# Five zero matmuls behind the first query projection taken out of TensorE's order

**Profile.** One profiled execution on the slowest core, in us unless ns is written; L12 is line 12 of the kernel. 1 busy time (PEld: TensorE's weight loads), 2 busy tenths in 40 slices (PEclk: granted clock), 3 DMA queues, 4 the chain that ended last, 5 costly groups with the idle time before them and its releaser, 6 DMA issues.

```text
span 128.0 us, 3522 instructions; the slowest of 8 cores (127.1 to 128.0 us)
## 1 busy us (share of the span) xinstructions
PE 119.4 (93%) x1370; PEld 80.2 (63%) x1370; DVE 93.3 (73%) x204; ACT 77.4 (60%) x143; POOL 22.5 (18%) x47
## 2 busy tenths in 40 slices
PE   6999988989989989999999999999999978999991
PEld 4279746546555545569689775665465434899970
DVE  2246999999879899399776299959995793385621
ACT  4346987671894686757963618668488687424210
POOL 8937300200010004062152003000101100010000
PEclk9999999999999999999999999999999999999999
DMA  3799999999407200003400000360260520000011
GB/s 87 176 95 163 177 203 230 328 303 197 164 4 122 47 0 5 0 5 38 75 5 0 0 0 0 55 116 5 35 129 5 82 46 0 5 3 0 0 41 41
DMA packets 4519, 9.56 MB, mean 75 GB/s; under 512 B 660, under 2 KB 2454, under 8 KB 4504
## 3 DMA queue, kind: packets, MB, share of 16 engines
q0 software_dynamic: 1296, 4.26, 22.1%
q1 hardware_dynamic: 3064, 4.82, 12.5%
q10 hardware_dynamic: 144, 0.27, 0.8%
HBM read 13.34 MB, written 0.26 MB: 106 GB/s over the span
## 4 chain that ended last, share of the span: by engine, by line
PE 65%; DVE 18%; issue 9%; ACT 3%; DMA 2%; POOL 0%; SPq 0%; ACTq 0%; DVEq 0%
PE psum L456 48%; PE od L456 16%; DVE mx L890 7%; DMA mrow<-in_mrow 2%; DVE xn L817 2%; DVE recip L915 1%; ACT masks L415 1%; DVE masks L411 1%; DVE mxw L905 1%; ACT L776 1%; DVE mxw L907 1%; DVE x L963 1%; DVE stat L800 1%; DVE qh L821 1%; PE psum L631 0%
## 5 line engine op out<-in xcount | busy, mean ns | idle before, releaser
L890 DVE TENSOR_REDUCE mx<-psum 128x4 f32<-128x1024 f32 x24 | 28.8, 1221 | 5.9 <-PE psum L456 5.9
L758 ACT ACTIVATE P<-psum 128x1024 f32<-128x1024 f32 x24 | 23.6, 1024 | 11.4 <-PE psum L456 11.1
L456 PE MATMUL psum<-masks,table 128*32 128x512 bf16 (+2 forms) x432 | 24.4, 360 | 1.4 <-issue 0.9
L415 ACT ACTIVATE masks<-idx,relu_bias 128x2048 bf16<-128x2048 bf16 (+2 forms) x9 | 16.5, 1835 | 5.1 <-PE psum L456 5.1
L411 DVE TENSOR_SCALAR masks<-idx,tables 128x2048 bf16<-128x2048 bf16 (+2 forms) x27 | 17.9, 696 | 0.0
L456 PEld LDWEIGHTS psum<-masks,table 128*32 128x32 bf16 x432 | 10.4, 96 | 10.4 <-issue 3.0
L456 PE MATMUL od<-P,V 128*32 128x256 f32 x192 | 12.8, 384 | 0.0
L456 PE MATMUL od<-P,ones 128*32 128x256 f32 x192 | 12.6, 380 | 0.0
L992 POOL DMA_DIRECT2D idx<-in_indices x9 | 5.3, 587 | 40.3 <-ACT masks L415 31.6
L999 POOL TENSOR_TENSOR rstd<-rstd,mhalf 128x1 f32<-128x1 f32 x8 | 4.9, 614 | 39.3 <-DVE rstd L804 39.3
L456 PE MATMUL psum<-KT,QT 26*128 26x256 f32 (+1 forms) x96 | 10.6, 319 | 1.1 <-issue 0.4
(11 more groups left out here) (137 smaller groups left out, 197.8 us busy)
## 6 DMA issues: line engine op xcount, KB each, us to landing
idx<-in_indices POOLq DMA_DIRECT2D x6, 512.0 KB, 7.2
w<-in_L_ffn_w SPq DMA_DIRECT2D x2, 1024.0 KB, 18.3
k_raw<-in_k SPq DMA_DIRECT2D x2, 512.0 KB, 15.1
idx<-in_indices POOLq DMA_DIRECT2D x2, 352.0 KB, 11.3
V<-in_v SPq DMA_DIRECT2D x1, 512.0 KB, 15.4
idx<-in_indices POOLq DMA_DIRECT2D x1, 384.0 KB, 5.3
later<-in_later SPq DMA_DIRECT2D x1, 325.0 KB, 19.5
first<-in_first ACTq DMA_DIRECT2D x1, 261.0 KB, 3.5
```

What stands on the lines that cost most here:

```text
L415: engine.activation(to, source, ACT.Relu, bias=relu_bias[:, j:j + 1], scale=(-1.0, 1.0)[j]).then_inc(index_masks_ready["act"], 1)
L456: return nc.tensor.matmul(o, l, r, start=start, stop=stop, skip_group_check=True)
L758: nc.scalar.activation(P[:, slot:slot + PAIR, :, :].rearrange("p u s t -> p u (s t)"), score_banks(name, b, k), ACT.Exp, scale=L.scale).th ...
L890: nc.vector.tensor_reduce(mx[i][:, b, :, PAIR * k:PAIR * k + PAIR].rearrange("p s u -> p u s"), score_banks(name, b, k).rearrange("p u (s ...
```

**Old kernel.**

- time, median of 3 (lowest, highest): 129.81 us (129.45, 129.91)
- the profiled execution's own time: 130.15 us
- its span, slowest core: 128.0 us (all cores 127.1 to 128.0)
- TensorE matmuls busy: 119.4 us, 93%, 1370 matmuls
- VectorE busy: 93.3 us, 73%
- ScalarE busy: 77.4 us, 60%
- GpSimd busy: 22.5 us, 18%
- chain that ended last: TensorE 65%, VectorE 18%, issue 9%, ScalarE 3%, DMA 2%

**Reference program.**

```python
x = x + jnp.tanh(g_xattn[0]) * _L0_xattn_ref(_layernorm(x, axis=-1), ctx_2048, mask, mask, Wq, bq, Wk, bk, Wv, bv)  # 16 heads of 8
x = x + jnp.tanh(g_ffn[0]) * _L0_ffn_ref(_layernorm(x, axis=-1), w_r, b_r, w1, b1, w2, b2)   # top half of the tokens, gelu
x = x + jnp.tanh(g_xattn[1]) * _L1_xattn_ref(_layernorm(x, axis=-1), ctx_2048, ctx_2048, gamma)  # 8 heads of 16
x = x + jnp.tanh(g_ffn[1]) * _L1_ffn_ref(_layernorm(x, axis=-1), lut, gate_idx, up_idx, down_idx)  # weights = lut[idx], silu
```

```python
q = jnp.einsum('oc,bct->bot', Wq, target) + bq[None, :, None]
k = jnp.einsum('oc,bcs->bos', Wk, source) + bk[None, :, None]
v = jnp.einsum('oc,bcs->bos', Wv, source) + bv[None, :, None]
dot = jnp.einsum('bhdt,bhds->bhts', q, k) / math.sqrt(HEAD_DIM)   # per head
dot = mask * dot - (1.0 - mask) * NEG
amap = jax.nn.softmax(dot, axis=-1) * mask
out = jnp.einsum('bhts,bhds->bhdt', amap, v)
```

**Patch.** The steps `fill.7` to `fill.11` leave TensorE's list. With each go one weight load and one matmul of 256 bf16 columns, and its wait for its bank; the next user of the bank then waits for the readers of the user before the fill. Fills 0 to 6 and all `warm` steps stay, and no other engine's list changes.

```diff
-        selk0.0.0.6 selk0.0.1.4 fill.7.0.5 selk0.1.0.1 selq0.0.0.6 selq0.0.1.5 projq.1.0.0 max0.0.0.2 fill.8.0.6 selk0.1.1.1 max0.0.1.4 lut.0.0.6
-        fill.9.0.1 warm.13.0 max0.0.2.2 fill.10.0.5 fill.11.0.1 turn0.0.0.5 selq0.1.0.4 selq0.1.1.0 max0.0.3.2 exp0.0.0.4 lut.0.1.6 lut.0.2.6
+        selk0.0.0.6 selk0.0.1.4 selk0.1.0.1 selq0.0.0.6 selq0.0.1.5 projq.1.0.0 max0.0.0.2 selk0.1.1.1 max0.0.1.4 lut.0.0.6
+        warm.13.0 max0.0.2.2 turn0.0.0.5 selq0.1.0.4 selq0.1.1.0 max0.0.3.2 exp0.0.0.4 lut.0.1.6 lut.0.2.6
```

**Estimate beforehand.** VectorE was taken to set the pace behind the first query projection; 0 us from the fills on the path plus 0 us from the bank waits gave 129.8 us, no change, range 129.2 to 131.0 us.

**Outcome.** Change in run time: +0.75%.

The changed kernel takes 131.0 us (130.11 to 131.7, 10 executions), the kernel before 129.86 us (129.45 to 133.22, 10 executions). The ratio is 1.0075, with a 95% interval from 1.0049 to 1.0102: slower by about 1 us, and beyond what the measurement leaves open.

The account below looks back on a forecast made before the run.

Parts of the forecast that it names:

- VectorE sets the pace: Behind the first query projection VectorE, not TensorE, bounds: busy 2.93 of 3.00 us from 17.00, 3.93 of 4.00 from 20.00.
- the bank waits: Waits for a free bank in front of the five zero matmuls; their removal was forecast to gain 0 us.
- idle about 0.9 us before the turn matmul: Without fills 10 and 11, TensorE was forecast to idle this long before the first turn matmul at 19.82 us.
- one chance in five: Chance given to TensorE's clock falling back to the slow pace behind the first turn matmul, for 132 us.
- the chain's 4.62 us of TensorE work: TensorE work on the chain behind 21.43 us; at the slow pace about half of it would be added.
- The work that was taken out: Five zero matmuls of 256 columns, fills 7 to 11; forecast as 0 us gained on the path.
- the 0.3 us of the prediction: Time in TensorE's order that fills 7, 8 and 9 were said to take, not on the path.
- Score pair 1: Starts at 16.66 us; might start about 0.2 us earlier, but VectorE reads it only at about 18.1 us.

**Why the prediction was wrong.**

**What it said.** No change, 129.8 us: the five matmuls stand in waits of TensorE while VectorE sets the pace, so taking them out removes nothing from the path; and TensorE's clock would probably hold without them. Measured were 131.0 us, the upper end of the range that was given, and a ratio of 1.0075 (1.0049 to 1.0102).

**The main cause.** Without the five zero matmuls the clock of TensorE falls on some cores from 2.4 GHz to 1.2 GHz, in the traces mostly around the first turn matmul (`turn0.0.0`), and the slowest of eight cores sets the time. In two profiled executions of the changed kernel 7 of 16 cores fell between 0.1 us ahead of that matmul and 2.3 us behind it; in two of the kernel before, none of 16 did. Those seven took 108.3 to 110.0 us from the turn matmul to their end, the seven cores of the changed kernel that kept their clock 107.6 to 107.8 us. Over all executions under 140 us whose clocks are on record, 88 of 176 cores of the changed kernel have a mean clock that shows a spell at half clock, and in each of the 22 executions the longest core is one of them; in the kernel before it is 9 of 544 cores. With the five zero matmuls put back as writes to another bank it was 1 core of 88 and the lowest time 129.45 us, with all five put into the wait in front of the turn matmul 2 of 88 and 129.29 us; the changed kernel had no execution of 22 under 130.08 us. The first of these two edits leaves out the bank waits of the fills, so the waits are not the cause.

**The step that failed.** The prediction saw that TensorE would idle about 0.9 us before the turn matmul (0.97 us were measured), and that its clock might fall. It gave this one chance in five and called it "unlikely, since between 16.6 and 20 us most of its work stays". That was a look at how much work was left, with no row of this kernel in which TensorE had so little to do and kept its clock. TensorE's busy time from 17 to 20 us went from 2.33 us to 1.79 us, its waits in front of score pair 2 (`max0.0.2`) and of the turn matmul became 0.24 and 0.97 us, and this was enough on part of the cores. The prediction also said nothing of the eight cores. The metric takes the slowest, and in the changed kernel 2 to 8 cores of each execution had a low spell: what is a matter of chance for a core becomes the rule for the time. Which cores fell around the turn matmul goes with the moment at which their clock had first risen. Of the ten cores of the changed kernel whose turn matmul came at 19.4 to 19.8 us and whose clock first rose after 8 us, the five with a rise at 9.1 to 9.8 us all fell, and the five with a rise at 8.6 to 8.8 or 10.2 to 10.4 us did not. The Trainium skill, page "TensorE: Matmul & The Clock Gate", section "What's actually happening", says that "the default state is throttled, and activity releases the throttle", and that the window over which the monitor looks runs freely and does not restart with the kernel. The traces agree: the clock first rose at 8.6 to 10.4 us on some cores and at 3.7 to 4.6 us on others, and cores with the same 0.97 us wait fell or did not.

**The size on that side.** For the case that the clock fell, the prediction added about half of the chain's 4.62 us of TensorE work, for 132 us. The half had no reason in its own rows, in which a zero matmul takes 0.21 us at the slow pace and 0.11 us at the other: work that runs at the slow pace all through would take about twice as long. The runs show that the loss goes by how long the spell lasts and where it lies. A spell of 3.4 us that began 0.3 to 0.4 us behind the turn matmul cost 0.5 to 0.9 us by the end (108.3 to 108.5 us from the turn matmul on, against 107.6 to 107.8 us), one that began 2.3 us behind it about 1.4 us (109.1 and 109.2 us). The two cores on which it lasted 6.8 us came near the price: 2.2 us (109.9 and 110.0 us).

**What held.** The work that was taken out and the bank waits were worth nothing on the path. On cores that kept their clock the changed kernel needs 107.6 to 107.8 us from the first turn matmul to the end, the kernel before 107.7 to 108.2 us in its first profile and, on the cores whose clock held to the end, 107.7 to 108.0 us in its second; a gain, if it is one, of 0.1 to 0.3 us. The first three of the five took 0.06, 0.05 and 0.12 us of TensorE's order, nearer 0.2 us than the 0.3 us of the prediction, and that changed nothing. Score pair 1 (`max0.0.1`) did not come 0.2 us earlier: it starts 3.20 us ahead of the turn matmul (16.23 and 19.43 us on core 3) where it was 3.16 us (16.66 and 19.82 us on core 5 of the kernel before), and VectorE has no use for it before either way.

**What is open.** Two cores of the first profile of the changed kernel fell not at the turn matmul but 19.5 us behind it, in work that the change does not touch. They lost more than the cores that fell right behind the turn matmul (109.6 us from there on, about 2.0 us more than the cores that kept their clock), and one of them was the slowest core of that execution (128.4 us). No other profile shows this, and no run here tells whether it has to do with the change. So the fall at the turn matmul is shown as a loss of 0.5 to 0.9 us on a core, while the median of the executions without the clock of 0.81 went up by 1.4 us, from 129.6 us (46 executions with clocks on record) to 131.0 us (22). Longer and later spells make the rest: in ten of the 22 the longest core's mean clock is 0.970 to 0.972, as in a spell of 6.8 us, but how they are spread over the kernel is seen in two traces only. The first three zero matmuls have a share: with them alone out, 9 of 96 cores had a low spell and five of 12 executions were at 130.81 to 131.04 us, while with the last two alone out it was 29 of 96 cores and most executions were at 130.1 to 130.5 us. Why the first three cost less often, and more when they do, is not shown.

**What to carry to other kernels.**

A matmul whose result nobody reads may be what holds TensorE's clock: before taking one out of a wait, ask what TensorE does in the microseconds around it, and how long and how dense the work behind it is that would run at half clock. For a program on many cores, multiply: here a low spell on one core in eleven (9 of 96) reached half of the executions, and one on every second core (88 of 176) reached all 22 of them, as a steady loss of over 1 us. A single look at one core can miss it, so compare the granted clock core by core, over all executions, and compare the cores that kept it to see what the edit costs by itself.

**What the runs showed of the hardware.**

- The clock fell after waits of 0.24 and 0.97 us in front of two steps, with matmuls between them, and not after one long idle time. In section "A second HAM failure mode: psum-queue depth-cycling" of the page "TensorE: Matmul & The Clock Gate", the Trainium skill describes that short idle times between groups of matmuls can make the clock swing; these traces show one such fall and rise.
- Zero operands count as work here: with five matmuls of a zero tile, 0.72 us in all, in the 0.97 us wait, 2 of 88 cores had a low spell, without them 88 of 176.
- What a spell of 3.4 us at half clock costs depends on where it lies: 0.5 to 0.9 us right behind the first turn matmul, about 1.4 us when it began 2.3 us behind it, and about 2.0 us when it began 19.5 us behind it. In the last place the chain runs over TensorE alone. The value products there, from the chain of core 0 of the first profile of the changed kernel (spell from 38.0 to 41.4 us) and from that of core 3, which kept its clock:

```profile
37.85 3.41 PE od L456 x32
38.57 1.86 PE od L456 x32
```
